# Transposed x kept in PSUM, the row above scaled by ScalarE, banks dealt out anew, prologue rearranged

**Profile.** How to read it: one execution, slowest core, us unless ns; L and a number is a source line. 1 busy time by engine, 2 the same in 40 slices (tenths; PEclk the granted TensorE clock), 3 DMA queues, 4 the chain that set the end, 5 groups by cost and what they waited for, 6 DMA issues and landing times.

```text
span 392.9 us, 7172 instructions
## 1 busy us (share of the span) xinstructions
PE 374.8 (95%) x2580; PEld 346.8 (88%) x2580; DVE 329.8 (84%) x639; ACT 235.9 (60%) x521; POOL 243.5 (62%) x179
## 2 busy tenths in 40 slices
PE   6799999999999999999999999999999999999996
PEld 4688998998899899899998989899889989998986
DVE  2899879798897988889798888979889797978744
ACT  3499467392845829285591937649293673938360
POOL 6369655668555576755558665556865556676650
PEclk9899999999999999999999999999999999999999
DMA  7600231321323122232412323141132112021011
GB/s 222 194 14 1 48 113 32 81 66 42 107 47 117 30 72 73 43 108 43 119 24 50 96 48 107 39 119 27 36 110 46 60 33 75 15 61 36 0 55 53
DMA packets 51043, 26.16 MB, mean 67 GB/s; under 512 B 33088, under 2 KB 51008, under 8 KB 51008
## 3 DMA queue, kind: packets, MB, share of 16 engines
q1 hardware_dynamic: 50304, 25.18, 23.6%
q10 hardware_dynamic: 544, 0.52, 0.4%
q0 software_dynamic: 160, 0.01, 0.2%
HBM read 9.97 MB, written 8.39 MB: 47 GB/s over the span
## 4 chain that ended last, share of the span: by engine, by line
PE 44%; DVE 41%; ACT 6%; issue 5%; DMA 2%; POOLq 1%; POOL 0%; DVEq 0%
PE psum L221 14%; PE psum L223 13%; PE psum L222 13%; DVE mixk L565 9%; DVE x_lo L557 4%; DVE stats L531 4%; DVE mixr L565 4%; DVE diff L553 4%; DVE t_lo L572 4%; DVE xT L545 4%; DVE pT_lo L656 3%; ACT x_hi L425 3%; DVE neg_max L630 2%; DMA bias<-in_L_attn_bk 2%; PE psum L312 2%
## 5 line engine op out<-in xcount | busy, mean ns | idle before, releaser
L486 ACT ACTIVATE probs<-psum,neg_max 128x512 f32<-128x512 f32 (+1 forms) x64 | 33.5, 530 | 117.9 <-DVE neg_max L630 117.2
L746 POOL TENSOR_TENSOR act<-relu 128x512 f32<-128x512 f32 x32 | 51.8, 1639 | 66.7 <-ACT relu L493 66.7
L221 PE MATMUL psum<-v_hi,pT_hi 128*128 128x256 f32 x160 | 46.1, 288 | 7.1 <-DVE t_lo L572 7.1
L710 POOL TENSOR_TENSOR rstd<-var_eps,neg_half 128x4 f32<-128x4 f32 x16 | 16.8, 1049 | 53.7 <-DVE var_eps L540 53.7
L750 POOL TENSOR_TENSOR act_lo<-act,act_hi 128x512 fp32r<-128x512 f32 x32 | 48.0, 1520 | 0.7 <-ACT act_hi L509 0.7
L565 DVE SCALAR_TENSOR_TENSOR mixk<-diff,mu_k,xT 128x512 f32<-128x512 f32 x32 | 45.5, 1462 | 0.0
L223 PE MATMUL psum<-v_hi,pT_lo 128*128 128x256 f32 x160 | 45.2, 283 | 0.0
L222 PE MATMUL psum<-v_lo,pT_hi 128*128 128x256 f32 x160 | 45.2, 282 | 0.0
L716 POOL TENSOR_TENSOR mixk_lo<-mixk,mixk_hi 128x1024 fp32r<-128x1024 f32 x16 | 38.6, 2413 | 8.5 <-ACT mixk_hi L443 8.5
L638 DVE SCALAR_TENSOR_TENSOR x_all<-psum,inv_sum,x_all 128x256 f32<-128x256 f32 x64 | 28.1, 479 | 14.0 <-PE psum L223 12.1
L221 PEld LDWEIGHTS psum<-v_hi,pT_hi 128*128 128x128 f32 x160 | 30.5, 191 | 9.2 <-issue 9.2
(11 more groups left out here) (124 smaller groups left out, 1262.3 us busy)
## 6 DMA issues: line engine op xcount, KB each, us to landing
x_all<-in_L_attn_x SPq DMA_DIRECT2D x15, 512.0 KB, 4.6
out<-x_all SPq DMA_DIRECT2D x15, 512.0 KB, 3.2
squares<-xn SPq DMA_DIRECT2D x224, 32.0 KB, 1.9
x_all<-in_L_attn_x SPq DMA_DIRECT2D x2, 256.0 KB, 4.4
out<-x_all SPq DMA_DIRECT2D x4, 128.0 KB, 1.7
raw_q<-in_L_attn_Wq ACTq DMA_DIRECT2D x1, 256.0 KB, 4.3
raw_k<-in_L_attn_Wk ACTq DMA_DIRECT2D x1, 256.0 KB, 5.2
raw_kf<-in_L_ffn_W_k SPq DMA_DIRECT2D x1, 256.0 KB, 6.1
```

What stands on the lines that cost most here:

```text
L221: nc.tensor.matmul(dst, s_hi, m_hi, start=(n == 0), stop=False)
L486: nc.scalar.activation(probs[:, PROB_AT[i]:PROB_AT[i] + (i + 1) * P], score_tile(i, (i + 1) * P), ACT.Exp, bias=neg_max[:, i:i + 1], accum ...
L710: nc.gpsimd.tensor_tensor(rstd[:, :], var_eps[:, :], neg_half[:, :], ALU.pow).then_inc(rstd_ready, 1)
L746: nc.gpsimd.tensor_tensor(act[:, o, :], relu[:, o, :], relu[:, o, :], ALU.mult).then_inc(act_ready, 1)
```

**Old kernel.**

| what | value |
|---|---|
| time, median of 3 runs | 394.71 us (394.47 to 395.5) |
| profiled execution: its time, its span | 394.72 us, 392.9 us |
| PE busy | 374.8 us, 95% |
| DVE busy | 329.8 us, 84% |
| ACT busy | 235.9 us, 60% |
| POOL busy | 243.5 us, 62% |
| first 20 us: PE busy, granted clock | 13.93 us, 0.91 |
| 139 to 162 us: PE, DVE, ACT, POOL busy | 22.41, 20.19, 14.22, 14.54 us |
| DVE, `diff`, 128x1024, 15 times | 30.1 us, 2007 ns each |
| DVE, `mixk` from `diff` and `xT`, 128x512, 32 times | 45.5 us, 1462 ns each |
| DVE, `mixr` from the same, 128x512, 32 times | 24.4 us, 801 ns each |
| DVE, `t_lo` from PSUM and `t_hi`, 128x512, 32 times | 20.6 us, 680 ns each |
| ACT, `t_hi` from PSUM, 128x512, 32 times | 20.4 us, 642 ns each |

**Reference program.**

```python
# x is (16, 512, 256) float32; all weights are 256 x 256
xn = (x - mean(x)) / sqrt(var(x) + 1e-5)                  # over the last axis
k = xn @ Wk.T + bk;  q = xn @ Wq.T + bq;  v = xn @ Wv.T + bv
scores = where(causal, (q @ k.T) * 256 ** -0.5, -inf)     # per batch, 512 x 512
attn = softmax(scores) @ v
prev = xn moved down by one row, a zero row on top
xr = mu_r * xn + (1 - mu_r) * prev;  xk = mu_k * xn + (1 - mu_k) * prev
ffn = sigmoid(xr @ W_r) * (relu(xk @ W_k) ** 2 @ W_v)
out = x + attn + ffn
```

**Patch.** The transposed x no longer goes to `xT` in SBUF: PE (batches 0 and 1) or the DVE transposition (from batch 2) leaves it in PSUM banks 3 and 4, and `x_hi`, `x_lo` and the mixes read it there. `diff` is gone. ACT writes (1 - mu) times the row above into `prevk` and `prevr`, and DVE makes each mix as mu x + prev, with one input from PSUM and one from SBUF. The banks of t, v, the channel mix and the attention are others, with other waits. In a batch ACT makes x_hi between the two halves of relu, puts `prev` between the parts of `pT_hi`, and normalises x of b + 2 after the tanh instead of before it. In the prologue the biases come as rows and are transposed by PE, ACT normalises two of the four tiles of x, the transposition of x stands between the halves of the product for `m`, and DVE makes every `w_lo`. The diff, cut to its core (`w_lo`, `x_lo` and the buffers left out; the waits of a stage shown for it):

```diff
-    WARM_UP = 6
+    WARM_UP = 9
+    KEEP_WARM = 4
...
     KEY_BANK = (5, 6)
     PROB_BANK = (7, 0, 1)
     GATE_BANK = (2, 5)
-    T_BANK = (6, 3)
-    V_BANK = (4, 2)
-    FFN_BANK = (5, 7)
-    ATTN_BANK = (3, 6)
+    T_BANK = (6, 7)
+    V_BANK = (1, 2)
+    FFN_BANK = (5, 0)
+    ATTN_BANK = (6, 7)
     ATTN_ORDER = (3, 2, 1, 0)
-    LAST_ATTN_BANK = {3: 6, 2: 3, 1: 4, 0: 2}
+    LAST_ATTN_BANK = {3: 6, 2: 7, 1: 3, 0: 4}
...
             def transpose_x(b):
                 pe.wait_ge(xn_ready, 4 * b + 4)
-                if b > 0:
-                    pe.wait_ge(v_lo_ready, 2 * b - 1)
+                if b > 0:
+                    pe.wait_ge(mixr_ready, b)
...
             def project_t(b):
                 pe.wait_ge(x_lo_ready, 2 * b + 2)
-                if b == 0:
-                    pe.wait_ge(xT_copied, NC)
-                else:
+                if b > 0:
                     pe.wait_ge(relu_ready, 2 * b)
-                    pe.wait_ge(attn_added, 4 * b - 4)
-                    if b < BY_SQUARES:
-                        pe.wait_ge(x_hi_ready, 2 * b + 2)
+                    pe.wait_ge(pT_lo_ready, 3 * b - 2)
...
             def project_v(b):
+                if b > 0:
+                    pe.wait_ge(pT_lo_ready, 3 * b)
                 for i in range(NT):
-                    if i == 2 and b > 0:
-                        pe.wait_ge(tanh_ready, 2 * b - 1)
...
+            def stay_warm(n):
+                for _ in range(n):
+                    nc.tensor.matmul(psum[:, 6, 0:2 * P], probs[:, 0:P], probs[:, 0:2 * P], start=True, stop=True)
+            def transpose_bias(names, rows):
+                for n in names:
+                    pe.wait_ge(b_loaded[n], 16)
...
             pe.wait_ge(zeroed, 1)
-            for _ in range(WARM_UP):
-                nc.tensor.matmul(psum[:, 7, 0:2 * P], probs[:, 0:P], probs[:, 0:2 * P], start=True, stop=True)
-            pe.wait_ge(consts_ready, 4)
+            stay_warm(WARM_UP)
+            pe.wait_ge(consts_ready, 5)
+            transpose_bias(("q", "k"), rows_qk)
             pe.wait_ge(w_loaded["kf"], 16)
             transpose_w("kf")
+            stay_warm(KEEP_WARM)
             pe.wait_ge(w_shifted["q"], 2)
             pe.wait_ge(w_shifted["k"], 2)
+            transpose_bias(("v",), rows_v)
             for c in range(NC):
                 for o in range(NC):
                     last = nc.tensor.matmul(psum[:, W_BANK["m"], c * D:(c + 1) * D], features(raw["k"][:, o, :])[:, c],
                                             features(raw["q"][:, o, :]), start=(o == 0), stop=(o == NC - 1))
+                if c == 0:
+                    transpose_x(0)
             last.then_inc(w_ready, 1)
-            transpose_x(0)
             pe.wait_ge(w_shifted["v"], 2)
             transpose_w("v")
-            for n in ("r", "vf"):
-                pe.wait_ge(w_loaded[n], 16)
-                transpose_w(n)
-            pe.wait_ge(w_lo_ready, ATTN_W_AT["m"])
+            pe.wait_ge(w_loaded["r"], 16)
+            transpose_w("r")
+            pe.wait_ge(w_loaded["vf"], 16)
+            pe.wait_ge(w_lo_ready, W_AT["kf"])
+            transpose_w("vf")
+            pe.wait_ge(w_lo_ready, W_AT["m"])
+            pe.wait_ge(shift_ready, 2)
             project_t(0)
-            pe.wait_ge(w_lo_ready, ATTN_W_AT["v"])
+            pe.wait_ge(w_lo_ready, W_AT["v"])
             project_v(0)
...
                 for i in SCORE_ORDER:
-                    if b == 0 and i > 1:
-                        pe.wait_ge(w_whole_ready, 4 - i)
-                    if i == 1:
-                        pe.wait_ge(v_lo_ready, 2 * b + 2)
+                    if i == 3:
+                        if b == 0:
+                            pe.wait_ge(w_lo_ready, W_AT["vf"])
+                        else:
+                            pe.wait_ge(ffn_gated, 2 * b)
+                    elif i > 0:
+                        pe.wait_ge(v_lo_ready, 2 * b + 3 - i)
...
-                if b == 0:
-                    pe.wait_ge(mix_w_lo_ready, MIX_W_AT["kf"])
-                else:
-                    pe.wait_ge(ffn_gated, 2 * b)
+                if b > 0:
                     pe.wait_ge(attn_added, 4 * b)
                 pe.wait_ge(mixk_lo_ready, b + 1)
...
-            def whole_x(c):
+            def upper_x(b):
+                if b < BY_SQUARES:
+                    sc.wait_ge(xT_ready, b + 1)
+                else:
+                    sc.wait_ge(xT_made, b - BY_SQUARES + 1)
+            def upper_x_chunk(b, c):
                 nc.scalar.activation(x_first[:, c, :], psum[:, XT_BANK[c], 0:P], ACT.Copy, bias=UNIT)
-                nc.scalar.activation(xT[:, c, 1:S + 1], psum[:, XT_BANK[c], :], ACT.Copy).then_inc(xT_copied, 1)
-            def upper_x(c):
                 nc.scalar.activation(x_hi[:, c, :], psum[:, XT_BANK[c], :], ACT.Copy, bias=UNIT).then_inc(x_hi_ready, 1)
-            def copy_x(b):
+            def weigh_previous(b, c):
                 sc.wait_ge(mixr_ready, b)
-                for c in range(NC):
-                    sc.wait_ge(xT_ready, 2 * b + c + 1)
-                    whole_x(c)
-                    upper_x(c)
-            def upper_next_x(b):
-                sc.wait_ge(xT_made, b - BY_SQUARES + 1)
-                nc.scalar.activation(x_hi[:, :, :], xT[:, :, 1:S + 1], ACT.Copy, bias=UNIT).then_inc(x_hi_ready, 1)
-                nc.scalar.activation(x_first[:, :, :], xT[:, :, 1:P + 1], ACT.Copy, bias=UNIT).then_inc(x_first_ready, 1)
-            def normalise(b):
+                sc.wait_ge(x_lo_ready, 2 * b + c + 1)
+                nc.scalar.activation(prevk[:, c, 1:S], psum[:, XT_BANK[c], 0:S - 1], ACT.Copy, scale=mu_left["k"][:, c:c + 1])
+                nc.scalar.activation(prevr[:, c, 1:S], psum[:, XT_BANK[c], 0:S - 1], ACT.Copy,
+                                     scale=mu_left["r"][:, c:c + 1]).then_inc(prev_ready, 1)
+            def normalise(b, tiles=range(NT)):
...
-            def whole_w(n):
-                nc.scalar.activation(raw[n][:, :, :], by_chunk(n), ACT.Copy, scale=W_SCALE[n]).then_inc(w_whole_ready, 1)
+            normalise(0, (2, 3))
             upper_w("kf")
-            whole_w("kf")
+            upper_x(0)
+            for c in range(NC):
+                upper_x_chunk(0, c)
             upper_w("m")
-            for c in range(NC):
-                sc.wait_ge(xT_ready, c + 1)
-                upper_x(c)
-            for c in range(NC):
-                sc.wait_ge(x_lo_ready, c + 1)
-                whole_x(c)
             upper_w("v")
-            upper_t(0)
             upper_w("r")
-            whole_w("r")
+            sc.wait_ge(mu_left_ready, 2)
+            weigh_previous(0, 0)
+            upper_t(0, (0,))
+            weigh_previous(0, 1)
+            upper_t(0, (1,))
             upper_w("vf")
-            whole_w("vf")
+            normalise(1)
             upper_v(0)
             upper_mix(0, mixk, mixk_hi, mixk_ready, mixk_hi_ready, key_ready)
             upper_mix(0, mixr, mixr_hi, mixr_ready, mixr_hi_ready, gate_ready)
-            normalise(1)
...
                 exps(b)
-                if b + 1 < BY_SQUARES:
-                    copy_x(b + 1)
-                elif following:
-                    upper_next_x(b + 1)
-                for o in range(NC):
-                    rectify(b, o)
+                rectify(b, 0)
+                if following:
+                    upper_x(b + 1)
+                    upper_x_chunk(b + 1, 0)
+                rectify(b, 1)
+                if following:
+                    upper_x_chunk(b + 1, 1)
                 for g, (lo, hi) in enumerate(PROB_GROUPS):
                     sc.wait_ge(pT_ready, 3 * b + g + 1)
                     nc.scalar.activation(pT_hi[:, lo:hi], psum[:, PROB_BANK[g], 0:hi - lo], ACT.Copy).then_inc(pT_hi_ready, 1)
+                    if following and g < NC:
+                        weigh_previous(b + 1, g)
                 for o in range(NC):
                     sc.wait_ge(relu_ready, 2 * b + o + 1)
                     nc.scalar.activation(act_hi[:, o, :], relu[:, o, :], ACT.Square).then_inc(act_hi_ready, 1)
-                if b + 2 < B:
-                    normalise(b + 2)
                 if b > 0:
                     sc.wait_ge(y_ready, 2 * b)
                 for h in range(2):
                     sc.wait_ge(gate_ready, 2 * b + h + 1)
                     nc.scalar.activation(gate[:, 2 * h:2 * h + 2, :], by_tile(GATE_BANK[h]), ACT.Tanh, scale=0.5).then_inc(tanh_ready, 1)
+                if b + 2 < B:
+                    normalise(b + 2)
                 if following:
                     upper_t(b + 1)
-                    upper_v(b + 1)
                     upper_mix(b + 1, mixk, mixk_hi, mixk_ready, mixk_hi_ready, key_ready)
                     upper_mix(b + 1, mixr, mixr_hi, mixr_ready, mixr_hi_ready, gate_ready)
+                    upper_v(b + 1)
...
             def transpose_squares(b):
```

(169 more changed lines are left out.)

14 lines of the change are left out of this document (3 added, 11 removed).

**After the run.** New time over old: 0.9838, so faster.

The kernel after takes 388.38 us (387.53 to 389.64, 4 runs) against 394.77 us before; the ratio is 0.9838, with a 95% interval of 0.9822 to 0.9854. The profiled execution took 388.61 us, its span is 386.8 us.

A forecast was written before the change was run, and what follows sets the result against it. The prediction took TensorE to bound the kernel, stopped by late t_lo. From 394.7 us it took 5.5 us for the steady batches and 1.5 us for the start-up, giving 387.7 us, with 8 chances in 10 for 385.0 to 392.5.

The forecast's parts named there:

- the main mechanism: Head of the attention: TensorE waits for t_lo, made too late by VectorE; less VectorE work removes 0.6 us in 12 batches.
- the steady part: Batches after the start-up: TensorE's t_lo waits total 7.1 us over 12 batches, of which 5.5 us was expected as gain.
- what was given back: Steady batches: 1.6 us of the 7.1 us kept back, since some new bank waits stand within half a microsecond.
- a mix at 680 ns: VectorE in a batch: mixk pair shrinks from 2.96 to about 1.3 us, with one PSUM and one SBUF input.
- tanh stays where it was: ScalarE in a batch: 2.4 us of added work, but normalising moves behind tanh, so tanh's time is unchanged.
- t_hi comes 2 us later: Steady batch: t_hi ready about 2 us later than before, with t_lo some 1.5 us before the attention.
- the new bank waits: Steady batches: some stand within half a microsecond, so 5.5 of the 7.1 us was expected.
- the loop through the squares: Steady batches: xn ends about 3 us later, 16 issues take 10.25 us; period 23.5 us, about 398 us; slower chance 0.08.
- 1.5 us net: Start-up: bias and xT waits shorten, t of batch 0 begins some 2 us earlier, VectorE's w_lo gives part back.
- The bias transfer: Start-up: TensorE's 2.4 us wait for raw_k stands behind it and was to shorten.

**Why the prediction was right.**

The forecast was 387.7 us, the measured time is 388.38 us (ratio to before 0.9838). The direction, the main mechanism and the total held. That the total came so close is in part luck: in the steady part the gain was 10.0 us where 7.1 was said, and what was given back 5.8 us where 1.6 was said.

- **What bounds the kernel.** The forecast named TensorE, stopped once in each of 12 batches at the head of the attention, because VectorE makes t_lo too late. This is the main cause of the gain, and it is shown: with only VectorE's diff of 2.0 us taken out of the kernel before (the mixes then use that of the first batch), no other wait or order changed, the wait vanished, the period fell from 23.20 to 22.37 us and the time from 394.7 to 384.7 us. In the kernel after the wait is gone too; t_lo ends 1.0 us before the attention (the forecast had 1.5).
- **How much that wait was worth: the step that failed.** The forecast held that "7.1 us is all that the steady part can give", the sum of the waits. It is worth 10.0 us: a stop of 0.59 us made its batch 0.83 us longer, since the listed wait counts from the end of the last matmul, while matmuls without a stop overlap (starts 0.12 us apart, 0.87 us across the stop). A second case shows the same: with the normalisation put ahead of the tanh again, the kernel stopped 0.41 us in a batch and its period grew by 0.69 us, from 22.54 to 23.23 us, and the time to 394.69 us.
- **What VectorE saves.** The forecast took a mix at 680 ns, from an instruction with one PSUM and one SBUF input; it takes 742 ns, against 1462 and 801 ns before. The saving is not in the PSUM input by itself: mixr took 735 to 741 ns from two SBUF inputs wherever GpSimd was idle. VectorE is busy 279.8 instead of 329.8 us.
- **ScalarE.** It was said that tanh stays where it was and t_hi comes 2 us later. From the first exp of a batch, tanh starts 9.86 us (before 9.90) and t_hi ends 14.3 us (before 12.3) behind.
- **What is given back.** The forecast set 1.6 us aside for the new bank waits, and named the loop through the squares as the way to a slower kernel, at 398 us. The loop did bind, but not in every batch, and it reached TensorE through one of the new bank waits, that of t for pT_lo (0.63 us at 125.61 us): normalising ends 3 us later, and the 16 transfers of squares take between 10.25 and 11.58 us to issue, so the transposition waited in 10 of 14 batches, 8.1 us in all. With 4 of the 16 issued by GpSimd every period was 22.54 us and the time 385.17 us: the loop takes back 3.2 us. Besides, an undisturbed period is 22.54 us and not the 22.37 us that the kernel before reaches without its wait. TensorE waits for nothing in either; three stages have matmuls 0.12 instead of 0.1175 us apart. Over 13 periods that is 2.2 us, and its cause is open. It is not the new order or the operands in PSUM as such: with only the loading of the biases put back, and every batch as in the kernel after, undisturbed periods were 22.40 us. So the steady part gave 10.0 - 3.6 - 2.2 = 4.2 us, where 3.6 us is what its 13 periods exceed 22.54 us by; 5.5 was forecast.
- **The start.** Forecast 1.5 us net, measured 2.2 us at the first exp of batch 1. The first product for t begins 3.0 us sooner (15.15 instead of 18.12 us), and a wait of 1.8 us for VectorE's last w_lo gives part back, as said. The bias transfer, which the forecast credited, did get shorter (VectorE's sum with the bias at 7.73 instead of 9.50 us), but its share is small in this kernel: with the biases loaded the old way that sum came at 9.02 us and the product for t still began at 15.45 us, since filler matmuls keep TensorE busy until 10.1 us in the kernel after and 10.5 us in that run, ahead of the product for m. That run took 390.62 us all the same, because its clock fell later, at 20 to 30 us.
- **The fillers, which the forecast did not name.** In the kernel before, TensorE idled 2.4 us and ran the product for m with starts 0.43 us apart, the lower of the clock's two levels (1.2 GHz; the stretch from 10 to 15 us has a mean of 0.66), in 3.50 us. With only the fillers added to that kernel the starts were 0.23 us apart, the upper level (2.4 GHz), the product took 2.06 us, the first exp of batch 1 came 1.1 us sooner, and the time was 393.44 us. The Trainium skill, "TensorE: Matmul & The Clock Gate", section "Part 1: The HAM clock gate", says that the share of clock pulses passed on follows how busy the engine has been. The trace of the kernel before agrees: 0.66 behind the idle time, 1.00 with the fillers. But in the kernel after they earn nothing at that point: without them the product for m took 0.8 us more and began 1.1 us sooner, and the first exp of batch 1 came at 48.99 instead of 49.08 us. That run took 390.75 us, 2.4 us more, for a reason that stays open. How the 2.2 us of the start divide between the fillers, the biases, the dropped copy of xT and the new order is thus not shown.

**What to carry to other kernels.**

Where one engine is busy to 95%, price each of its stops at more than its listed wait: here 0.24 us more in one case and 0.28 us in another. Read it from the starts of the instructions on both sides of the stop, or take away the work that causes it, as was done with diff. Before an instruction is moved back on an engine that is not the bottleneck, follow what it starts: moving the normalisation behind the tanh freed the tanh, and put a chain of 16 slow issues onto the path. And look at the spread of such a chain, not its best case: the one batch of rows behind the forecast showed 10.25 us, others in the same trace up to 11.7 us. The kernel after with 4 of its 16 issues moved to GpSimd computes the same and takes 385.17 us.

**What the runs showed of the hardware.**

- VectorE and GpSimd slowed each other where VectorE had two SBUF inputs. GpSimd's square of relu, 128x512, took 1639 ns beside diff, and 1042 ns in the kernel after; act_lo went from 1520 to 1300 ns; VectorE's mixk from 1462 to 742 ns once its one input is in PSUM. In the kernel before, mixr, from the same two SBUF inputs, took 735 to 741 ns in the 30 cases in which GpSimd was idle, and 1745 and 1777 ns in the two beside a GpSimd instruction. With diff left out of that kernel GpSimd's square took 1177 ns. The Trainium skill, "SBUF — State Buffer", section "SBUF: two separate sides", states that the two share a port pair as an exclusive lock, which a VectorE instruction with two SBUF inputs takes against a GpSimd one that reads SBUF. The traces agree that the two hold each other up in that case and hardly otherwise (742 and 1042 ns); whether one is held for the other's whole instruction they don't show.
- A transfer of squares, 32 KB from SBUF to SBUF, kept SyncE for 601 ns in the median and up to 1637 ns, in both kernels alike (1622 ns before). Issued by GpSimd, four took 2.25 us beside SyncE's twelve (8.47 us). The Trainium skill, "DMA: Bandwidth & Descriptors", section "Issuing engines are not separate DMA queues", says that issuing from several engines saves only the sequencer's time; here that time was the path, and saving it was worth 3.2 us.
- The granted clock fell behind a stop of 1.8 us, where TensorE waited for VectorE's last w_lo, in some executions and not in others of the same program. The run with GpSimd's four issues shows it: 0.85 and 0.81 in the stretches 20 to 25 and 25 to 30 us of the execution that took 386.85 us (mean clock 0.996), means of stretches with both levels, the lower (1.2 GHz) and the upper (2.4 GHz), while the three with a mean of 1.0 took 384.86 to 385.29 us.
